# A layer norm moved from VectorE to ScalarE in a scan-and-experts kernel on one core

## The chip, the cores and the metric

One core of one Trainium2 chip runs the whole program. The metric is device time in microseconds (us) of one execution. Three runs of the kernel before took 1238.6, 1241.31 and 1241.8 us; the median is 1241.31 us.

## The reference

For each of 32 sequences of 256 tokens of width 128 the reference computes

- `h = layernorm(x) * (1 + ca) + sa`, where `sa`, `ca`, `ga` and the like come from a small conditioning product;
- a selective scan on `h`: a projection, a causal convolution of 4 taps, `silu`, `dt`, and 256 steps of `state = clip(state * exp(dt * A) + dt * B * x, -10, 10)`, `y = C . state`; then `o = y * silu(z) @ out_w + out_b + h`, a layer norm of `o` with `ln_g` and `ln_beta`, and `x = x + ga * that`. This norm of `o`, `(o - mean) / sqrt(var + 1e-5)`, is what the change touches;
- a layer norm of the new `x`, a router that picks 2 of 8 experts for each token, the experts (`gelu(h Wu) Wd`), a shared expert beside them, and `x = x + gb * (shared + experts)`.

## The kernel before, in words

**Rounds.** The 256 time steps are cut into 16 chunks of 16 steps (`T = 16`, `CH = 16`); a chunk holds 512 tokens, four tiles of 128. The loop `macros(body)` goes over rounds c = -2 to 15, and each engine writes its part of a round as a list of steps k = 0 to 15. In a round the stages work on different chunks: `norm` on chunk c+2, `prep` on c+1, `scan` on c, `post` (output projection, norm of `o`, second norm) on c-1, `ffn` (routing and experts) on c-2 and `moe` (bringing the expert results home) on c-3. So `post` is in the loop for rounds 1 to 15, `moe` for rounds 3 to 15, and `norm` until round 13. The last chunk's `post` and the last two chunks' experts stand behind the loop, in code of their own.

**The scan sets the beat.** In every step VectorE runs `decay_state` (L1052), which multiplies the decays that TensorE has transposed into PSUM by the state, and, at the end of the step, `clip_state` (L1061), each in two halves. TensorE adds the inputs in between (`add_inputs`, L1456), reads out (L1475) and turns the next decays (`turn_decays`, L1436), which waits for `clip_state` half by half. All other work of VectorE in a step stands between `decay_state` and `clip_state` or behind the latter, in program order. TensorE places its other products (experts L1586 and L1543, projections, transposes L1482) between those of the scan.

**The order around the change.** No planner is at work: each engine's order is the order of the `if k == ...` blocks. On GpSimd a round goes: at k = 3, when VectorE has written the places of the tokens (`place`, L1278), eight indirect DMAs that scatter rows to the experts (L603); at k = 5 an add (L613); at k = 6 eight indirect DMAs that gather the results, `gather(q, 0)` and `gather(q, 1)`, four tiles each (L554); at k = 7 `inverse_root`, two small instructions on 4 columns (L531 adds epsilon, L533 is the power of -0.5), for the norm of `o`; at k = 9 an add on `base` (L631); at k = 10 scale, shift and residual of `o` (L638, L641, L648), then `inverse_root` for the first norm, chunk c+2 (the same lines, 5 columns), then half of `b_rows` (`b_tile`, L543, 1024 columns); at k = 11 scale and shift of `h` (L659, L662), which wait for VectorE.

On VectorE: at k = 8 `moments(o, ...)` (L977, L980) gives mean and variance; at k = 9, between `decay_state` and `clip_state`, it waits for the root and runs `normalise` (L985) on the four tiles of `o`; at k = 10 `moments(x_in, ...)`, at k = 11 `normalise` of `h` (L985, five tiles), behind the root of that norm; at k = 12 and 13 the same for the third norm. `normalise` is one `tensor_scalar` of 128x128 for each tile, subtract the mean, multiply by the root, and it adds one to its semaphore (`on_done` for `o`), for which GpSimd waits ahead of L638.

On ScalarE at k = 8 to 11: copies of transposed expert inputs (`keep_slots`, L803), gelus (L795), at k = 10 a table load for exponentials (L769) and then decays (L783), and copies of expert results (L811). At k = 1 it runs an `Identity` with bias (L837), at k = 3 four `Silu` of 128x128 with bias (L851), at k = 14 a plain copy (L901). SP issues the loads of weights and slots.

Of the kernel before, what the change touches and what calls it, by code (L numbers as in the profile page):

```python
# [26 lines left out]
ALU = mybir.AluOpType  # L27
ACT = mybir.ActivationFunctionType

NB, L, D, N, K = 32, 256, 128, 32, 4  # L30
F, E, MOD = 256, 8, 6
P = 128
T = 16
TOK = T * NB
NT = TOK // P
# [12 lines left out]
BATCHES, PER = 4, 4  # L48
TILES = (2 * TOK - E) // P + E
# [49 lines left out]
def active(stage, c):  # L99

    return 0 <= c - LAG[stage] < CH
# [45 lines left out]
def adaln_block(nc, x, in_w, in_b, conv_w, conv_b, a_log, b_w, b_b, c_w, c_b, dt_w, dt_b, out_w, out_b,  # L147
                ln_g, ln_beta, wg, w_ffn, c_t, wmod, out, slots_in, slots_out):
    ctx = ExitStack()
    with ctx:  # L150
        def sb(name, shape, dt=F32):
            return ctx.enter_context(nc.sbuf_tensor(name, shape, dt))
# [4 lines left out]
        def sem(name):  # L157
            return ctx.enter_context(nc.semaphore(name))
# [66 lines left out]
        o = sb("o", [P, NT, D])  # L225
        bn2 = sb("bn2", [P, NT, 6])
        mv2 = sb("mv2", [P, NT, 2])
        ve2 = sb("ve2", [P, NT])
        rstd2 = sb("rstd2", [P, NT])
        x_res = sb("x_res", [P, NT, D])  # L230
        x2 = sb("x2", [P, NT, D])
        bn3 = sb("bn3", [P, NT, 6])
# [56 lines left out]
        set_up = sem("set_up")  # L289
# [34 lines left out]
        ve2_done = sem("ve2_done")  # L324
        rstd2_done = sem("rstd2_done")
        on_done = sem("on_done")
        x2_step = sem("x2_step")
        mv3_done = sem("mv3_done")
        ve3_done = sem("ve3_done")
# [170 lines left out]
            store_out(q + 2)  # L500
            sp.wait_ge(stored, MOVES * CH)

        CONSTS = 3 + 1 + 3
        CLIPPED = 3 + 1 + 5 + E + 2 + E * PER + TILES + 1

        @block.gpsimd
        def _(pool):
# [20 lines left out]
            def inverse_root(var, ve, rstd, n, mv_done, ve_done, rstd_done, q, per):  # L528

                pool.wait_ge(mv_done, per * (q + 1))  # L530
                nc.gpsimd.tensor_tensor(ve[:, :], var, eps_t[:, 0:1].broadcast_to([P, n]), ALU.add).then_inc(ve_done, 1)  # L531
                pool.wait_ge(ve_done, q + 1)
                nc.gpsimd.tensor_tensor(rstd[:, :], ve[:, :], minus_half[:, 0:1].broadcast_to([P, n]),  # L533
                                        ALU.pow).then_inc(rstd_done, 1)
# [13 lines left out]
                if i == 1:  # L548
                    last.then_inc(rows_done[half], 1)

            def gather(q, i):

                for j in range(NT):
                    nc.gpsimd.indirect_dma_start(  # L554
                        yg[:, i, j, :], None, slots_out[q % 2][:, :],
                        bass.IndirectOffsetOnAxis(ap=place[:, q % 2, i * NT + j:i * NT + j + 1], axis=0))\
                      .then_inc(gathered, 16)

            def body(c):
                norm, prep, scan, post, ffn, moe = (active(s, c) for s in STAGES)  # L560
                later = not isinstance(c, int)
                for k in range(T):
# [3 lines left out]
                    if k == 1 and prep:  # L566

                        q = c + 1
# [3 lines left out]
                        n = (K + K) * q  # L572
# [18 lines left out]
                    if k == 3 and ffn:  # L591

                        q = c - 2
# [13 lines left out]
                    if k == 5 and prep:  # L607

                        q = c + 1
# [5 lines left out]
                    if k == 6 and moe:  # L615

                        q = c - 3
                        pool.wait_ge(yo_stored[0], 32 * (q + 1))
                        pool.wait_ge(yo_stored[1], 32 * (q + 1))
                        if q >= 1:  # L620
                            pool.wait_ge(final_step, 2 * q)
                        gather(q, 0)
                        gather(q, 1)
                    if k == 7 and post:
                        q = c - 1
                        inverse_root(mv2[:, :, 1], ve2, rstd2, NT, mv2_done, ve2_done, rstd2_done, q, NT)
                    if k == 9 and ffn:
                        q = c - 2
                        pool.wait_ge(x2_step, 3 * (q + 1))
                        pool.wait_ge(base_step, 2 * q + 1)  # L630
                        nc.gpsimd.tensor_tensor(base[:, q % 2, :, :], base[:, q % 2, :, :], x2[:, :, :],  # L631
                                                ALU.add).then_inc(base_step, 1)
                    if k == 10:
                        if post:

                            q = c - 1
# [16 lines left out]
                    if k == 11 and norm:  # L653

                        q = c + 2
# [8 lines left out]
                    if k == 11 and prep:  # L664
                        q = c + 1
# [4 lines left out]
                    if k == 12 and post:  # L670
                        q = c - 1
# [3 lines left out]
                    if k == 13:  # L675
                        if post:

                            q = c - 1
# [6 lines left out]
                    if k == 15 and moe:  # L685

                        q = c - 3
# [11 lines left out]
            q = CH - 1  # L699
# [53 lines left out]
        def _(act):  # L753
# [43 lines left out]
            def keep_slots(m, c):  # L797

                full(f"turnx{m}", c)
                n = up_place(m, c)  # L800
                if n >= 1:
                    act.wait_ge(up_done[FT - 1], n)
                nc.scalar.activation(xg_t[:, 0:SIZES[m] * P], work[:, 0:SIZES[m] * P], ACT.Copy).then_inc(work_read, 1)  # L803
# [17 lines left out]
            def body(c):  # L821
                norm, prep, scan, post, ffn, moe = (active(s, c) for s in STAGES)
                for k in range(T):
                    if k == 0 and post:
                        q = c - 1
# [7 lines left out]
                    if k == 1 and prep:  # L833
                        full("xc", c)
                        if c >= 0:
                            act.wait_ge(conv_step, 2 * K * (c + 1))
                        nc.scalar.activation(xc[:, 2 * NB:2 * NB + TOK], work[:, :], ACT.Identity,  # L837
                                             bias=in_b_sb[:, 0:1]).then_inc(work_read, 1)
# [4 lines left out]
                    if k == 3 and prep:  # L843

                        q = c + 1
# [10 lines left out]
                    if k == 4 and prep:  # L856

                        q = c + 1
                        full("z", c)
                        if q >= 2:  # L860
# [3 lines left out]
                                             bias=in_b_sb[:, 1:2]).then_inc(work_read, 1)  # L864
                    if k == 5 and prep:

                        q = c + 1
# [7 lines left out]
                    if k == 7 and ffn:  # L875
                        q = c - 2
# [4 lines left out]
                    if k == 9 and ffn:  # L881
                        gelu(0, c)
                        keep_slots(1, c)
                    if k == 10 and ffn:
                        gelu(1, c)
                    if k == 11 and ffn:
# [60 lines left out]
        def _(dve):  # L947
# [8 lines left out]
            nc.vector.memset(edge[:, 0, CH - 1:CH], 0.0).then_inc(set_up, 1)  # L956
            nc.vector.memset(eps_t[:, :], EPS).then_inc(set_up, 1)
            nc.vector.memset(minus_half[:, :], -0.5).then_inc(set_up, 1)
            nc.vector.memset(zero_t[:, :], 0.0).then_inc(set_up, 1)
            nc.vector.memset(xc[:, 0:2 * NB], 0.0).then_inc(set_up, 1)  # L960
            nc.vector.memset(state[:, 1, :], 0.0).then_inc(set_up, 1)
# [1 line left out]
                nc.vector.memset(iota_e[:, 0, e:e + 1], float(e)).then_inc(set_up, 1)  # L963
            nc.vector.memset(hot[:, TAKES * NT, :], 0.0).then_inc(set_up, 1)
            nc.vector.memset(limits[:, :, :, :], FAR).then_inc(set_up, 1)
            n = 3 + 1 + 5 + E + 2
            dve.wait_ge(set_up, n)
            for e in range(1, E + 1):
                for i in range(PER):
# [12 lines left out]
            def normalise(dst, src, mv, rstd, tiles, done):  # L982

                for j in range(tiles):
                    nc.vector.tensor_scalar(dst[:, j, :], src[:, j, :], mv[:, j, 0:1], rstd[:, j:j + 1],  # L985
                                            ALU.subtract, ALU.mult).then_inc(done, 1)
# [77 lines left out]
            def body(c):  # L1064
                norm, prep, scan, post, ffn, moe = (active(s, c) for s in STAGES)
                for k in range(T):
# [11 lines left out]
                    if k == 5 and prep:  # L1078
                        q = c + 1
# [5 lines left out]
                    if k == 6 and prep:  # L1085
                        q = c + 1
# [5 lines left out]
                    if k == 6 and post:  # L1092

                        q = c - 1
# [7 lines left out]
                    if k == 7 and prep:  # L1102
                        q = c + 1
# [11 lines left out]
                    if k == 8 and ffn:  # L1115

                        q = c - 2
# [4 lines left out]
                                                gate_b[:, :, :].broadcast_to([P, NT, D]), ALU.mult).then_inc(base_step, 1)  # L1122
                        dve.wait_ge(base_step, 2 * q + 1)
                        nc.vector.sem_inc(work_read, 1)
                    if k == 9 and post:
                        q = c - 1
                        dve.wait_ge(rstd2_done, q + 1)
                        normalise(o, o, mv2, rstd2, NT, on_done)
                    if k == 10 and norm and c > -2:
                        dve.wait_ge(x_loaded, LOADS * (c + 3))  # L1130
                        moments(x_in, bn1, mv1, NT + 1, mv1_done)
                    if k == 11 and norm and c > -2:
                        q = c + 2
# [5 lines left out]
                    if k == 12 and post:  # L1139
                        q = c - 1  # L1140
                        dve.wait_ge(x2_step, 3 * (q + 1))
                        moments(x2, bn3, mv3, NT, mv3_done)
                    if k == 13 and post:
                        q = c - 1
# [22 lines left out]
                    if k == 1 and prep:  # L1167

                        q = c + 1
# [7 lines left out]
                    if k == 2 and post:  # L1177
                        q = c - 1
# [181 lines left out]
            q = CH - 1  # L1360
# [360 lines left out]
```

## Time and profile before

| what | value |
|---|---|
| runs, median (lowest to highest) | 1241.31 us (1238.6 to 1241.8) |
| the profiled execution: own time | 1244.29 us |
| its span | 1242.6 us, 36174 instructions |
| TensorE products | 1138.6 us busy, 92% |
| TensorE weight loads | 899.2 us, 72% |
| VectorE | 1000.9 us, 81% |
| ScalarE | 814.6 us, 66% |
| GpSimd | 784.8 us, 63% |
| granted TensorE clock, mean | 0.988 of full speed |

The profile is of one execution. Busy times overlap between engines. The issue of DMAs counts as busy on GpSimd only for the indirect ones. The span leaves out what lies before the first and behind the last instruction, 1.7 us. The granted clock is given as a share of 2.4 GHz, so that 0.50 is the lower level, 1.2 GHz.

### The profile page before, as it was taken

Reading aid. Unit: us, or ns where it says so; the run is one execution under the profiler, and the core shown is the slowest. Engines: PE = TensorE matmul, PEld = TensorE weight load, DVE = VectorE, ACT = ScalarE, POOL = GpSimd, SP = SyncE. Lnnn points to the kernel's source line nnn. Section 1 sums busy time; section 2 is a strip of 40 time slices with the busy share of each in tenths; the row PEclk is TensorE's granted clock in tenths of the full one; section 3 lists DMA queues with packets and bytes.
Section 4 is the critical chain, followed back from the end, with each engine's and each line's share of the span. In section 5 each row is a group of like instructions: output and inputs, shape, how many; then the busy total and the mean of one; then the engine's idle time right before and its main releaser. Section 6 shows DMA issues by size and latency. Waiting matters only on the chain.

```text
span 1242.6 us, 36174 instructions
## 1 busy us (share of the span) xinstructions
PE 1138.6 (92%) x13748; PEld 899.2 (72%) x13748; DVE 1000.9 (81%) x2536; ACT 814.6 (66%) x1654; POOL 784.8 (63%) x715
## 2 busy tenths in 40 slices
PE   2398989999999999999999989999999999999998
PEld 1176666878778687878778777877868787777876
DVE  4278889898988889797988879888888989787753
ACT  1674837776777777676667757677776767664432
POOL 2634365678686767677686767867676777636350
PEclk9999989999999999999999989999999999999999
DMA  4000003325143443424243432424443332424600
GB/s 124 18 2 11 2 19 102 111 67 158 51 142 105 135 113 122 114 76 133 71 135 112 133 104 76 147 60 131 118 135 104 124 113 72 126 72 135 184 23 14
DMA packets 129341, 117.83 MB, mean 95 GB/s; under 512 B 13712, under 2 KB 97424, under 8 KB 129168
## 3 DMA queue, kind: packets, MB, share of 16 engines
q1 hardware_dynamic: 120704, 100.14, 26.8%
q0 software_dynamic: 7168, 14.69, 3.8%
q8 instruction: 109, 1.79, 0.6%
q10 hardware_dynamic: 1296, 0.68, 0.3%
q14 instruction: 64, 0.52, 0.1%
HBM read 88.20 MB, written 27.26 MB: 93 GB/s over the span
## 4 chain that ended last, share of the span: by engine, by line
PE 54%; POOL 18%; DVE 13%; issue 10%; ACT 2%; SPq 0%; DMA 0%; DVEq 0%; POOLq 0%; ACTq 0%
PE scan_ps L1436 12%; PE scan_ps L1456 10%; POOL yg L554 7%; POOL slots_in L603 7%; PE up_ps L1586 7%; PE work L1543 7%; PE y_ps L1475 6%; PE work L1482 4%; DVE scan_ps L1052 3%; PE scan_ps L1645 3%; DVE state L1061 2%; PE work L1504 1%; PE scan_ps L1630 1%; PE up_ps L1630 1%; POOL h_res L613 1%
## 5 line engine op out<-in xcount | busy, mean ns | idle before, releaser
L783 ACT ACTIVATE decay<-dt,neg_a 128x256 f32<-128x256 f32 x1024 | 425.2, 498 | 1.1 <-DVE dt L1091 0.5
L1052 DVE TENSOR_TENSOR scan_ps<-scan_ps,state 128x512 f32<-128x512 f32 x512 | 332.5, 693 | 62.7 <-PE scan_ps L1436 59.9
L1061 DVE TENSOR_SCALAR state<-scan_ps 128x512 f32<-128x512 f32 x512 | 328.8, 683 | 66.7 <-PE scan_ps L1456 64.0
L1436 PE MATMUL scan_ps<-ident,decay 128*128 128x128 f32 x2048 | 300.9, 285 | 47.4 <-DVE state L1061 39.6
L1436 PEld LDWEIGHTS scan_ps<-ident,decay 128*128 128x128 f32 x2048 | 227.3, 143 | 105.9 <-DVE state L1061 81.9
L1456 PEld LDWEIGHTS scan_ps<-dtx_tok,b_rows 32*128 32x128 f32 x4096 | 168.6, 187 | 82.3 <-DVE scan_ps L1052 59.7
L1456 PE MATMUL scan_ps<-dtx_tok,b_rows 32*128 32x128 f32 x4096 | 220.2, 298 | 8.6 <-DVE scan_ps L1052 8.5
L1475 PE MATMUL y_ps<-state,c_diag 128*32 128x128 f32 x4096 | 165.5, 279 | 0.0
L603 POOL DMA_INDIRECT slots_in<-h,place x112 | 111.2, 993 | 69.1 <-issue 43.9
L795 ACT ACTIVATE hid<-up_ps 128x512 f32<-128x512 f32 (+1 forms) x140 | 77.7, 575 | 86.2 <-PE up_ps L1586 64.1
L543 POOL TENSOR_TENSOR b_rows<-b_tok,row_mask 128x1024 f32<-128x1024 f32 x64 | 121.4, 1909 | 18.7 <-PE scan_ps L1456 18.7
L554 POOL DMA_INDIRECT yg<-slots_out,place x112 | 106.7, 953 | 39.4 <-issue 33.3
L1475 PEld LDWEIGHTS y_ps<-state,c_diag 128*32 128x32 f32 x4096 | 96.6, 109 | 31.0 <-issue 0.5
L1586 PE MATMUL up_ps<-xg_t,w_batch 128*128 128x128 f32 x840 | 110.7, 287 | 0.4 <-issue 0.3
L1586 PEld LDWEIGHTS up_ps<-xg_t,w_batch 128*128 128x128 f32 x840 | 105.0, 203 | 3.3 <-issue 3.2
L1543 PE MATMUL work<-w_batch,hid 128*128 128x128 f32 x840 | 105.3, 278 | 0.0
L1543 PEld LDWEIGHTS work<-w_batch,hid 128*128 128x128 f32 x840 | 98.1, 192 | 1.6 <-issue 0.2
L803 ACT ACTIVATE xg_t<-work 128x512 f32<-128x512 f32 (+1 forms) x56 | 31.9, 571 | 100.3 <-PE work L1482 71.7
L690 POOL TENSOR_TENSOR yg<-yg,gate_b 128x512 f32<-128x512 f32 x13 | 16.7, 1281 | 81.1 <-DVE yg L1303 81.1
L769 ACT ACT_TABLE_LOAD x52 | 66.7, 1283 | 0.9
L586 POOL TENSOR_TENSOR cv<-cv,scratch 128x512 f32<-128x512 f32 x48 | 61.0, 1271 | 3.8
L531 POOL TENSOR_TENSOR ve<-mv,eps_t 128x4 f32<-128x4 f32 (+1 forms) x48 | 9.8, 203 | 74.4 <-DVE mv L980 63.8
(188 smaller groups left out, 1548.7 us busy)
## 6 DMA issues: line engine op xcount, KB each, us to landing
w_batch<-in_w_ffn SPq DMA_DIRECT2D x210, 256.0 KB
xg<-slots_in SPq DMA_DIRECT2D x42, 256.0 KB
slots_out<-yo SPq DMA_DIRECT2D x42, 256.0 KB, 3.2
x_in<-in_x SPq DMA_DIRECT2D x64, 64.0 KB, 2.3
x_res<-in_x SPq DMA_DIRECT2D x64, 64.0 KB, 3.2
out_y<-base SPq DMA_DIRECT2D x64, 64.0 KB, 1.8
xg<-slots_in SPq DMA_DIRECT2D x14, 192.0 KB
slots_out<-yo SPq DMA_DIRECT2D x14, 192.0 KB, 2.1
```

What stands on the lines that cost most here:

```text
L543: last = nc.gpsimd.tensor_tensor(b_rows[:, j, :, :, :], b_tok[:, j, :].unsqueeze(1).unsqueeze(3).broadcast_to([P, ROWS // BQ, N, BQ]), row ...
L554: nc.gpsimd.indirect_dma_start(yg[:, i, j, :], None, slots_out[q % 2][:, :], bass.IndirectOffsetOnAxis(ap=place[:, q % 2, i * NT + j:i * N ...
L603: nc.gpsimd.indirect_dma_start(slots_in[q % 2][:, :], bass.IndirectOffsetOnAxis(ap=place[:, q % 2, i * NT + j:i * NT + j + 1], axis=0), h2 ...
L783: nc.scalar.activation(decay[:, groups, n, :], dt[:, q % 2, tokens].rearrange("p (g b) -> p g b", b=BQ), ACT.Exp, scale=neg_a[:, n:n + 1]) ...
L795: nc.scalar.activation(hid[:, n % HBUF, f, 0:width], up_ps[f][:, 0:width], ACT.Gelu).then_inc(gelu_done[f], 1)
L1052: nc.vector.tensor_tensor(half_of(i), half_of(i), rows_of_state(k + 1, i), ALU.mult).then_inc(decayed, 1)
L1061: nc.vector.tensor_scalar(rows_of_state(k, i), half_of(i), -CLIP, CLIP, ALU.max, ALU.min).then_inc(state_done, 1)
L1436: last = nc.tensor.matmul(scan_ps[:, g // 2, g % 2 * D:(g % 2 + 1) * D], decay[:, at // BQ, :, :].rearrange("p n b -> p (n b)"), ident[:, ...
L1456: last = nc.tensor.matmul(scan_ps[:, g // 2, g % 2 * D:(g % 2 + 1) * D], b_rows[strip, j, at // BQ, :, :].rearrange("p n b -> p (n b)"), d ...
L1475: last = nc.tensor.matmul(y_ps[rows(tile), k // SPT, :], blocks[:, at:at + NB], state[:, k % 2, g * D:(g + 1) * D], start=(place == 0), st ...
L1543: last = nc.tensor.matmul(work[:, u * D:(u + 1) * D], hid[:, n % HBUF, f, u * P:(u + 1) * P], w[:, F + f * D:F + (f + 1) * D], start=(f == ...
L1586: last = nc.tensor.matmul(up_ps[f][:, u * P:(u + 1) * P], w_batch[:, m % 2, u, f * P:(f + 1) * P], xg_t[:, u * P:(u + 1) * P], start=True, ...
```

## The change: the norm of o on ScalarE as scale and bias

In the rounds of the loop (chunks 0 to 14; the last chunk, behind the loop, keeps the old form) the four `normalise` instructions on `o` leave VectorE. ScalarE runs `Identity(rstd * o + centre)` in their place, at k = 9 behind `keep_slots(1)`. GpSimd makes `centre = mean * (-rstd)` with two more instructions on 4 columns behind the root. The second half of `gather(q, 1)`, two of the eight gathers, moves from k = 6 to k = 8, behind the root.

```diff
+        minus_rstd = sb("minus_rstd", [P, NT])
+        centre = sb("centre", [P, NT])
+        minus_one = sb("minus_one", [P, 1])
...
+        centre_step = sem("centre_step")
...
-            def gather(q, i):
-
-                for j in range(NT):
+            def gather(q, i, tiles=range(NT)):
+
+                for j in tiles:
...
                         gather(q, 0)
-                        gather(q, 1)
+                        gather(q, 1, range(0, NT // 2))
                     if k == 7 and post:
                         q = c - 1
                         inverse_root(mv2[:, :, 1], ve2, rstd2, NT, mv2_done, ve2_done, rstd2_done, q, NT)
+                        pool.wait_ge(rstd2_done, q + 1)
+                        nc.gpsimd.tensor_tensor(minus_rstd[:, :], rstd2[:, :], minus_one[:, 0:1].broadcast_to([P, NT]),
+                                                ALU.mult).then_inc(centre_step, 1)
+                        pool.wait_ge(centre_step, 2 * q + 1)
+                        nc.gpsimd.tensor_tensor(centre[:, :], mv2[:, :, 0], minus_rstd[:, :], ALU.mult).then_inc(centre_step, 1)
+                    if k == 8 and moe:
+                        gather(c - 3, 1, range(NT // 2, NT))
...
+                    if k == 9 and post:
+                        q = c - 1
+                        act.wait_ge(centre_step, 2 * (q + 1))
+                        for j in range(NT):
+                            nc.scalar.activation(o[:, j, :], o[:, j, :], ACT.Identity, bias=centre[:, j:j + 1],
+                                                 scale=rstd2[:, j:j + 1]).then_inc(on_done, 1)
...
-                    if k == 9 and post:
-                        q = c - 1
-                        dve.wait_ge(rstd2_done, q + 1)
-                        normalise(o, o, mv2, rstd2, NT, on_done)
```

## Rows read from the trace of the kernel before

**Rows 1.** The page's section 4, the chain that ended last, shares by engine.

```profile
PE 54%; POOL 18%; DVE 13%; issue 10%; ACT 2%; SPq 0%; DMA 0%; DVEq 0%; POOLq 0%; ACTq 0%
```

**Rows 2.** Waits of VectorE: in total, times, longest.

```profile
DVE o L985 <- POOL rstd L533: 26.8, 14, 3.3
```

**Rows 3.** Timeline of VectorE in round 10: start us, us, engine, line.

```profile
782.42 0.38 DVE L980 BATCH_NORM_AGGREGATE mv<-bn 128x2 f32<-128x6 f32 x4
...
788.17 2.08 DVE L985 TENSOR_SCALAR o<-o,mv,rstd 128x128 f32<-128x128 f32 x4 [1.84 <-POOL rstd L533]
...
797.50 1.41 DVE L985 TENSOR_SCALAR h<-x_in,mv,rstd 128x128 f32<-128x128 f32 x5
799.17 1.29 DVE L1061 TENSOR_SCALAR state<-scan_ps 128x512 f32<-128x512 f32 x2 [0.27 <-PE scan_ps L1456]
```

**Rows 4.** Timeline of GpSimd in round 10.

```profile
783.34 0.94 POOL L554 DMA_INDIRECT yg<-slots_out,place  x1 [0.30 <-issue]
...
785.84 0.94 POOL L554 DMA_INDIRECT yg<-slots_out,place  x1 [0.30 <-issue]
786.79 0.22 POOL L531 TENSOR_TENSOR ve<-mv,eps_t 128x4 f32<-128x4 f32 x1
...
788.12 1.26 POOL L631 TENSOR_TENSOR base<-base,x 128x512 f32<-128x512 f32 x1
790.33 1.27 POOL L638 TENSOR_TENSOR o<-o,gate_g 128x512 f32<-128x512 f32 x1 [0.94 <-DVE o L985]
...
794.73 1.18 POOL L533 TENSOR_TENSOR rstd<-ve,minus_half 128x5 f32<-128x5 f32 x1
795.89 1.91 POOL L543 TENSOR_TENSOR b_rows<-b_tok,row_mask 128x1024 f32<-128x1024 f32 x1
```

**Rows 5.** Timeline of VectorE in round 2, with no gathers on GpSimd.

```profile
220.06 1.10 DVE L985 TENSOR_SCALAR o<-o,mv,rstd 128x128 f32<-128x128 f32 x4
```

**Rows 6.** Timeline of TensorE in rounds 10, 14 and 15.

```profile
790.90 1.26 PE L1436 MATMUL scan_ps<-ident,decay 128*128 128x128 f32 x8 [1.69 <-DVE state L1061]
...
1071.53 1.42 PE L1436 MATMUL scan_ps<-ident,decay 128*128 128x128 f32 x8 [1.71 <-DVE state L1061]
...
1141.01 1.25 PE L1436 MATMUL scan_ps<-ident,decay 128*128 128x128 f32 x8 [0.95 <-DVE state L1061]
```

**Rows 7.** Timeline of ScalarE in round 10.

```profile
766.00 1.28 ACT L851 ACTIVATE xs<-cv,conv_b_sb 128x128 f32<-128x128 f32 x4
...
789.25 0.60 ACT L803 ACTIVATE xg_t<-work 128x512 f32<-128x512 f32 x1 [0.23 <-PE work L1482]
```

**Rows 8.** Groups by line, ScalarE: busy us, mean ns, idle before them.

```profile
L795 ACT ACT_TABLE_LOAD x42 | 53.9, 1283 | 0.7
...
L837 ACT ACTIVATE xc<-work,in_b_sb 128x512 f32<-128x512 f32 x16 | 10.8, 678 | 3.8 <-PE work L1504 3.8
...
L901 ACT ACTIVATE h_t<-work 128x512 f32<-128x512 f32 x15 | 9.0, 597 | 22.3 <-PE work L1482 22.3
```

**Rows 9.** The norm of h behind its root, timelines of GpSimd and VectorE, round -1.

```profile
47.13 1.90 POOL L543 TENSOR_TENSOR b_rows<-b_tok,row_mask 128x1024 f32<-128x1024 f32 x1
...
47.19 2.95 DVE L985 TENSOR_SCALAR h<-x_in,mv,rstd 128x128 f32<-128x128 f32 x5 [1.20 <-POOL rstd L533]
```

**Rows 10.** The chain that ended last, round 10: start us, us.

```profile
800.31 0.87 PE scan_ps L1436 x8
```

**Rows 11.** Windows, round 6: length, PE, PEld, DVE, ACT, POOL, PEclk, DMA, GB/s.

```profile
502.60:505.60 3.00, 3.00 (x16) 3.00 (x15) 2.33 (x7) 0.00 (x0) 2.84 (x3) 0.50 0.02 4
```

**Rows 12.** Timeline of VectorE: the norm of o in rounds 5 and 6.

```profile
429.70 2.08 DVE L985 TENSOR_SCALAR o<-o,mv,rstd 128x128 f32<-128x128 f32 x4 [1.56 <-POOL rstd L533]
...
499.58 2.08 DVE L985 TENSOR_SCALAR o<-o,mv,rstd 128x128 f32<-128x128 f32 x4 [1.85 <-POOL rstd L533]
```

**Rows 13.** The chain in round 9, between two gathers.

```profile
703.77 2.09 issue
```

More of the change, by code:

```diff
@@ L501, in _ @@
             sp.wait_ge(stored, MOVES * CH)
-        CONSTS = 3 + 1 + 3
-        CLIPPED = 3 + 1 + 5 + E + 2 + E * PER + TILES + 1
+        CONSTS = 3 + 1 + 4
+        CLIPPED = 3 + 1 + 6 + E + 2 + E * PER + TILES + 1
         @block.gpsimd
@@ L958, in _ @@
             nc.vector.memset(minus_half[:, :], -0.5).then_inc(set_up, 1)
+            nc.vector.memset(minus_one[:, :], -1.0).then_inc(set_up, 1)
             nc.vector.memset(zero_t[:, :], 0.0).then_inc(set_up, 1)
@@ L965, in _ @@
             nc.vector.memset(limits[:, :, :, :], FAR).then_inc(set_up, 1)
-            n = 3 + 1 + 5 + E + 2
+            n = 3 + 1 + 6 + E + 2
             dve.wait_ge(set_up, n)
```

## The prediction

> **What bounds the kernel now.** I read the chain of waits first: half of it is TensorE, but 18% is GpSimd and 13% VectorE [rows 1]. An engine that is idle a third of the time stands on the chain, so I looked for where it gets there. The waits of VectorE show one: 14 times the norm of o waited for GpSimd's root, 26.8 us in all [rows 2]. The timelines of round 10, typical of rounds 3 to 15 in which the eight gathers run, show how. Mean and variance of o are there at 782.80 [rows 3], but GpSimd issues gathers until 786.78 and only then makes the root [rows 4]. VectorE starts at 788.17, and its four instructions take 2.08 us instead of the 1.10 us of round 2 [rows 3, 5]: GpSimd began its add on base 0.05 us before [rows 4], and VectorE's first instruction stands until that ends. TensorE sits idle for 1.69 us, until the state of this step is clipped [rows 6]. Behind that it is busy until the next round, and a norm of h follows at k = 11 with no wait at all [rows 3].
>
> **The wait at k = 9: a gain.** The four instructions leave VectorE, so the clip of step 9 waits for TensorE alone. TensorE's idle 1.69 us go, and part of the 0.38 us by which transposes fed half by half (1.25 us) outlast those that find all ready (0.87 us) [rows 6, 10]: the scan runs ahead by about 1.9 us. In rounds 14 and 15, which have no norm of h, this stays won: 1.9 us and, with 0.95 us of idle time, 1.2 us [rows 6]. In round 1 VectorE itself is the bound and saves part of 1.10 us, I take 0.8 (between 0 and 1.1); round 2 is bound by TensorE, 0.
>
> **GpSimd: hidden.** It now issues six gathers (until 784.28), then the root (1.33 us from L531 to L631, until 785.6), two multiplications of 4 columns. The nearest row is the addition of 4 columns, 0.22 us, with 0.08 us between dependent ones; they are ready at 786.2. If each cost as much as the power, some 1.05 us, it would be 787.9. Two gathers (1.25 us apart, 0.16 us to start) end at 788.6, the add on base at 789.8 [rows 4]. What hides all that is that GpSimd waits for the norm anyway, next point; 1.6 us of cover are left, so the upper price just fits. The later half of the gathers is needed only at k = 14.
>
> **ScalarE: the norm comes later.** Its program puts it behind the gelu of the first batch and the copy of the second, which ends at 789.85 (0.09 us less for the overlap of neighbours) [rows 7]. Four 128x128 instructions with one operand by partition take 1.28 us [rows 7]. Ours have two such operands; the nearest rows for one more are the `Identity` with bias, 678 ns, against the copy of the same size, 597 ns [rows 8], so 0.08 us each: 1.60 us, between 1.28 (the second is free) and 1.9 (no overlap). The norm is done at 791.36, and L638 starts at 791.44 instead of 790.33 [rows 4]: 1.11 us later, though the scan is now 1.9 us ahead. A rule of the Trainium skill speaks against this move: the page "ScalarE: Activation LUTs", section "Rules for kernel authors", gives additions and multiplications to VectorE. By the rows VectorE does it in 1.10 us when nothing locks it and in 2.08 us here, so against the locked time ScalarE wins 0.5 us, and by the rule's view, against the free time, it loses 0.5 us; on the sum neither acts, since the start of ScalarE's turn counts more.
>
> **The next wait: k = 11.** GpSimd's order behind L638 is fixed: scale, shift, residual, then the root of the norm of h, ready 5.58 us behind the start of L638 (790.33 to 795.91 [rows 4]), so at 797.02. VectorE, ahead by 1.9 us, is at this norm at 795.6 instead of 797.50, and waits 1.4 us. Then it starts together with `b_rows`, which follows that root on GpSimd with no wait and takes 1.91 us [rows 4]. The same meeting happened once in the trace, at 47.13: there the five instructions took 2.95 us instead of 1.41 [rows 9, 3]. So the norm ends at 797.06 + 2.95 = 800.01. From the end of a norm to TensorE's next transposes it is 0.65 us (790.25 to 790.90), so 800.66 instead of 800.31, and, fed half by half, they take 1.25 instead of 0.87 us [rows 6, 10]: 0.74 us later than before. Everything behind (up to the next places at k = 3, from which GpSimd's gathers start) moves with it. The norm of h runs in rounds 3 to 13 under gathers, 11 times: +8.1 us. With ScalarE at 1.28 us it is +0.42, at 1.9 us +1.04 each, so +4.6 to +11.4.
>
> **The clock.** Behind the idle time at k = 9, TensorE was granted 0.50 of its clock, 1.2 instead of 2.4 GHz, in rounds 6, 7, 8, 9 and 14 and not in the other eight (round 6 stands for them [rows 11]). From round 5 to 6 the norm of o lies 69.88 us later; from 6 to 10 it takes 288.59 us, which is 9.07 more than four times that, of which 1.79 is a gather issued late [rows 12, 3, 13] (2.09 instead of 0.30). So four drops cost 7.3 us, 1.8 each. With the change the idle time stands at k = 11, and is longer: TensorE is done with what doesn't need the clipped state at 800.31 - 1.9 = 798.4, and goes on at 800.66, so 2.3 us. I take five drops for the four in the rounds with a norm of h, +1.7, and none in round 14, -1.8. Bounds: none (-7.3) and all eleven (+12.5).
>
> **Sum**: -0.8 (round 1) - 1.9 - 1.8 (round 14) - 1.2 (round 15) + 8.1 + 1.7 = +4.1 us against the profiled execution's own 1244.29 us (span 1242.6 and 1.7 around it), so 1248.4. That execution lay 3.0 us above the median of the runs, 1241.31; I take the same off: **1245.5 us**. The measurement can tell about 0.3%, 3.7 us, from no change.
>
> **Rivals.**
>
> 1. The lock at k = 11 doesn't strike: VectorE gets in first, or `b_rows` leaves it alone. Then the norm ends at 798.4, TensorE goes on at 799.1, 0.9 us earlier than before in each of 11 rounds (-9.5), its idle time is too short for a drop (-7.3), and -5.7 of rounds 1, 14 and 15: -22.5, so 1219. The point is who starts first within 0.05 us. For it: only the start decides. Against it: `b_rows` started first at 47.13 [rows 9], as the add on base did at 788.12 [rows 3, 4], and nothing stands between the root and `b_rows`. The Trainium skill says, on the page "SBUF — State Buffer", section "SBUF: two separate sides", that of GpSimd and a VectorE instruction on both ports the one that starts first holds the shared ports for its whole length; by that rule this rival is a matter of order alone, and the rows agree (0.98 us lost to the add, 1.54 to `b_rows`).
> 2. The wait moves as forecast, but no drop of the clock follows it: +8.1 - 5.7 - 7.3 = -4.9, so 1236.5, a little faster. For it: eight of the 13 rounds with such a wait had no drop. Against it: the new idle time is longer.
> 3. The drops follow in all 11 rounds: +8.1 - 5.7 + 12.5 = +14.9, so 1256. For it: once a drop had come it came in four rounds running. By the sum above, with five drops, the change is just slower than can be told from none; each further one adds 1.8.
> 4. The change isn't what it says: `Identity` behind the gelus needs a table load of 1.28 us [rows 8] at k = 9, the norm ends so much later, and 11 rounds add 14 us to the sum: 1259.5. Against it: the `Copy` of L803 stands right behind gelus with no load ahead of it [rows 7], and `Identity` at L837 has none of its own [rows 8].
>
> **How the numbers follow.** Forecast 0.52, its own range 1239 to 1251 by the price of ScalarE and by two drops more or less; rival 1 0.08, rival 2 0.14, rival 3 0.20, rival 4 0.03, others 0.03. Faster by over 0.3%: rival 1, most of rival 2 and 0.02 of the forecast, 0.20. Within: the forecast's lower half, 0.24, and the rest, 0.12: 0.36. Slower: 0.44. The range, 1234 to 1257, leaves out rivals 1 and 4 and the edges of 2 and 3.
>
> **What would show it.** VectorE's wait for the root of o is gone, and a wait of about 1.4 us ahead of the norm of h stands in rounds 3 to 13, whose first instruction takes 1.8 to 1.9 us and whose five take 2.9. GpSimd waits for ScalarE ahead of L638 by some 1.6 us, and starts it 1.5 to 1.6 us behind the second copy of expert inputs on ScalarE. TensorE's longest idle time stands at k = 11, about 2.3 us, and the low clock follows it. A round without a drop is 70.6 us instead of 69.9. I am wrong if `b_rows` and the norm of h run side by side without loss, if the norm on ScalarE ends before 790.3 on this time scale (a root and copy that come earlier than I read), or if some wait in round c grows that starts from the moved gathers.

## The result and the profile after

| | before | after |
|---|---|---|
| runs, median | 1239.95 us (1238.29 to 1241.8, 4 runs) | 1253.49 us (1252.11 to 1256.84, 4 runs) |
| the profiled execution: own time, span | 1244.29, 1242.6 us | 1252.64, 1250.9 us |
| granted clock, mean | 0.988 | 0.980 |
| VectorE, ScalarE, GpSimd busy | 1000.9, 814.6, 784.8 us | 992.8, 837.6, 792.7 us |

The ratio is 1.0113 (95% interval 1.0085 to 1.014): against these four runs of the kernel before, the change costs about 14 us. The kernel before was run again beside the experiments, with medians of 1242.8 us (17 runs), 1242.58 us (28) and 1241.91 us (9), and against these the changed kernel lies some 11 to 12 us higher. The prediction was slower, 1245.5 us, between 1234 and 1257. The two profiled executions lie only 8.3 us apart; the sums below are made against those. The ratio of each experiment is against the kernel before in the same session.

The waits of VectorE and GpSimd in the changed kernel (in total, times, longest). VectorE's wait for the root of o [rows 2] is gone from the loop (one of 2.8 us is left behind it, where the last chunk keeps the old form). Its wait for the root of h has grown, from 2.7 us in 3 places to this, and GpSimd's wait for ScalarE has come:

```profile
DVE h L1003 <- POOL rstd L537: 18.5, 15, 1.3
...
POOL o L649 <- ACT o L899: 26.7, 15, 5.5
```

The timelines of round 10 of the changed kernel, first ScalarE (start us, us):

```profile
795.64 0.60 ACT L814 ACTIVATE xg_t<-work 128x512 f32<-128x512 f32 x1 [0.23 <-PE work L1496]
796.14 1.64 ACT L899 ACTIVATE o<-o,centre,rstd 128x128 f32<-128x128 f32 x4
```

GpSimd:

```profile
792.38 0.20 POOL L635 TENSOR_TENSOR centre<-mv,minus_rstd 128x4 f32<-128x4 f32 x1
...
795.03 1.29 POOL L642 TENSOR_TENSOR base<-base,x 128x512 f32<-128x512 f32 x1
797.85 1.27 POOL L649 TENSOR_TENSOR o<-o,gate_g 128x512 f32<-128x512 f32 x1 [1.53 <-ACT o L899]
...
802.07 1.20 POOL L537 TENSOR_TENSOR rstd<-ve,minus_half 128x5 f32<-128x5 f32 x1
803.26 1.90 POOL L547 TENSOR_TENSOR b_rows<-b_tok,row_mask 128x1024 f32<-128x1024 f32 x1
```

VectorE:

```profile
803.31 2.96 DVE L1003 TENSOR_SCALAR h<-x_in,mv,rstd 128x128 f32<-128x128 f32 x5 [1.32 <-POOL rstd L537]
```

TensorE:

```profile
804.06 0.66 PE L1496 MATMUL work<-ident,xg 128*128 128x128 f32 x4
806.93 1.81 PE L1450 MATMUL scan_ps<-ident,decay 128*128 128x128 f32 x8 [2.22 <-DVE state L1079]
808.53 2.92 PE L1557 MATMUL work<-w_batch,hid 128*128 128x128 f32 x16
```

Read them in this order. `centre` is ready at 792.58, but ScalarE turns to the norm only behind its copy, at 796.14, and is done at 797.78. GpSimd has waited for it 1.53 us and goes on at 797.85. The root of the norm of h is ready at 803.27, `b_rows` starts at 803.26, VectorE at 803.31, and its five instructions take 2.96 us; the first of them lies beside the whole of `b_rows`. TensorE, done at 804.72, stands for 2.22 us, and what it does next is slow: the transposes take 1.81 us where fed by halves they took 1.25 us [rows 6], 16 products 2.92 us. The windows behind the wait (length, PE, PEld, DVE, ACT, POOL, PEclk, DMA, GB/s) show why, against two of round 8, the one round from 3 to 13 with no low clock (the wait ends there at 664.51 us, here at 806.93):

```profile
662.00:665.00 3.00, 0.79 (x7) 0.47 (x5) 3.00 (x7) 2.67 (x7) 1.81 (x2) 1.00 0.88 309
665.00:668.00 3.00, 3.00 (x38) 2.77 (x36) 2.50 (x11) 1.13 (x3) 2.92 (x3) 1.00 0.09 31
...
805.70:808.70 3.00, 1.77 (x9) 1.73 (x10) 2.47 (x6) 2.43 (x7) 2.27 (x2) 0.74 0.56 182
808.70:811.70 3.00, 3.00 (x25) 2.88 (x27) 1.85 (x9) 0.21 (x1) 2.90 (x4) 0.69 0.00 0
```

A mean of 0.74 and of 0.69 is a part of the stretch at the lower level, 1.2 GHz. In the changed kernel the low clock begins within 0.6 us of the end of the wait at k = 11 in ten of the rounds 3 to 13. In round 8, and in round 2, TensorE waits as long (2.21 and 2.19 us) and no low clock comes.

**Where the time went, by rounds.** The cast of the places (k = 3) marks a round in each kernel. In the trace of before:

```profile
198.31 0.17 DVE L1278 CAST place<-place_f 128x8 uint32<-128x8 f32 x1
266.21 0.17 DVE L1278 CAST place<-place_f 128x8 uint32<-128x8 f32 x1
...
1045.11 0.17 DVE L1278 CAST place<-place_f 128x8 uint32<-128x8 f32 x1
1115.94 0.17 DVE L1278 CAST place<-place_f 128x8 uint32<-128x8 f32 x1
```

and of after:

```profile
199.42 0.17 DVE L1292 CAST place<-place_f 128x8 uint32<-128x8 f32 x1
269.81 0.17 DVE L1292 CAST place<-place_f 128x8 uint32<-128x8 f32 x1
...
1058.19 0.17 DVE L1292 CAST place<-place_f 128x8 uint32<-128x8 f32 x1
1125.53 0.17 DVE L1292 CAST place<-place_f 128x8 uint32<-128x8 f32 x1
```

| stretch | before | after | difference | forecast |
|---|---|---|---|---|
| start to round 2 | 198.31 | 199.42 | +1.1 | -0.8 |
| round 2 to 3 | 67.90 | 70.39 | +2.5 | 0 |
| round 3 to 14, eleven rounds | 778.90 | 788.38 | +9.5 | +9.8 |
| round 14 to 15 | 70.83 | 67.34 | -3.5 | -3.7 |
| the rest of the span | 126.66 | 125.37 | -1.3 | -1.2 |
| sum | 1242.6 | 1250.9 | +8.3 | +4.1 |

### The profile page after: what moved, and what is told of

The parts are those of the page before. It is cut to its first block, busy times and chain, and to the rows that moved or that the text cites. A ratio compares the mean times of both kernels' runs of the same rounds, so it can differ in the third digit from the quotient of the medians.

```text
span 1250.9 us, 36205 instructions
## 1 busy us (share of the span) xinstructions
PE 1143.8 (91%) x13748; PEld 906.9 (72%) x13748; DVE 992.8 (79%) x2477; ACT 837.6 (67%) x1714; POOL 792.7 (63%) x745
## 3 DMA queue, kind: packets, MB, share of 16 engines
q1 hardware_dynamic: 120704, 100.14, 26.9%
## 4 chain that ended last, share of the span: by engine, by line
PE 65%; DVE 16%; issue 7%; POOL 6%; ACT 4%; DVEq 1%; SPq 0%; DMA 0%; POOLq 0%; ACTq 0%
PE scan_ps L1450 18%; PE scan_ps L1470 12%; PE y_ps L1489 7%; PE work L1557 7%; PE up_ps L1600 6%; PE work L1496 5%; DVE state L1079 5%; DVE scan_ps L1070 3%; PE scan_ps L1659 3%; DVE h L1003 2%; ACT o L899 2%; POOL rstd L537 1%; PE scan_ps L1644 1%; PE up_ps L1644 1%; POOL o L652 1%
## 5 line engine op out<-in xcount | busy, mean ns | idle before, releaser
L1450 PE MATMUL scan_ps<-ident,decay 128*128 128x128 f32 x2048 | 307.0, 289 | 51.1 <-DVE state L1079 43.2
L1450 PEld LDWEIGHTS scan_ps<-ident,decay 128*128 128x128 f32 x2048 | 233.5, 146 | 108.2 <-DVE state L1079 83.8
L1557 PE MATMUL work<-w_batch,hid 128*128 128x128 f32 x840 | 111.5, 289 | 0.0
L1557 PEld LDWEIGHTS work<-w_batch,hid 128*128 128x128 f32 x840 | 106.3, 205 | 1.0 <-issue 0.2
L1600 PE MATMUL up_ps<-xg_t,w_batch 128*128 128x128 f32 x840 | 105.1, 278 | 0.0
L1600 PEld LDWEIGHTS up_ps<-xg_t,w_batch 128*128 128x128 f32 x840 | 98.1, 192 | 3.0 <-issue 2.2
L822 ACT ACTIVATE yo<-work 128x512 f32<-128x512 f32 (+1 forms) x42 | 23.6, 562 | 55.4 <-PE work L1557 55.4
```

The lines of the kernel that those rows point to most:

```text
L1450: last = nc.tensor.matmul(scan_ps[:, g // 2, g % 2 * D:(g % 2 + 1) * D], decay[:, at // BQ, :, :].rearrange("p n b -> p (n b)"), ident[:, ...
L1557: last = nc.tensor.matmul(work[:, u * D:(u + 1) * D], hid[:, n % HBUF, f, u * P:(u + 1) * P], w[:, F + f * D:F + (f + 1) * D], start=(f == ...
L1600: last = nc.tensor.matmul(up_ps[f][:, u * P:(u + 1) * P], w_batch[:, m % 2, u, f * P:(f + 1) * P], xg_t[:, u * P:(u + 1) * P], start=True, ...
```

## The experiments

Theory A: ScalarE's turn comes late, so that GpSimd's chain behind the norm, and with it the norm of h, is late and meets `b_rows`; TensorE's idle time then brings the low clock. Rivals: the moved gathers cost; ScalarE's 1.64 us cost wherever they stand; the low clock is a matter of its own. The norm that follows in time is called by its place: of o (k = 9), of h (k = 11), the third (k = 13).

**e1: only the gathers split.** The kernel before with

```diff
-                        gather(q, 1)
+                        gather(q, 1, range(0, NT // 2))
...
+                    if k == 8 and moe:
+                        gather(c - 3, 1, range(NT // 2, NT))
```

> The kernel before with only the gathers split (six at k = 6, two behind the root at k = 8); the norm of o stays on VectorE. Theory A (ScalarE's late turn delays L638, and the norm of h meets b_rows behind it): the root is there when VectorE comes, the norm of o takes 1.1 us unlocked, L638 starts 0.4 us earlier than before, the norm of h meets b_rows (2.5 to 2.9 us) but 0.8 us earlier than before in each round; TensorE's idle time at k = 9 is gone and with it the low clock: 1215 to 1225 us. Theory B (the moved gathers and their DMAs are what costs): slower than before, over 1245.

1215.77 us, ratio 0.9785 (0.9756 to 0.9813): the change had a part that gains 2%, and the rest of it took that back and more. The timelines of GpSimd and of VectorE in e1, at the norm of o and at the norm of h:

```profile
766.64 0.94 POOL L554 DMA_INDIRECT yg<-slots_out,place  x1 [0.30 <-issue]
767.60 0.21 POOL L531 TENSOR_TENSOR ve<-mv,eps_t 128x4 f32<-128x4 f32 x1
...
771.52 1.28 POOL L633 TENSOR_TENSOR base<-base,x 128x512 f32<-128x512 f32 x1
772.75 1.27 POOL L640 TENSOR_TENSOR o<-o,gate_g 128x512 f32<-128x512 f32 x1
```

```profile
769.55 1.11 DVE L987 TENSOR_SCALAR o<-o,mv,rstd 128x128 f32<-128x128 f32 x4
778.81 2.35 DVE L987 TENSOR_SCALAR h<-x_in,mv,rstd 128x128 f32<-128x128 f32 x5
```

In this round the norm of o neither waits nor is held up (1.11 instead of 2.08 us), and GpSimd goes from the add on base to the scaling of o with no gap. A round takes 68.4 us instead of 69.88. The norm of h still lies beside `b_rows` (2.35 us).

**e4: the changed kernel with all eight gathers ahead of the root**, the other half of the same question.

```diff
-                        gather(q, 1, range(0, NT // 2))
+                        gather(q, 1)
...
-                    if k == 8 and moe:
-                        gather(c - 3, 1, range(NT // 2, NT))
```

> The changed kernel with all eight gathers ahead of the root again. Theory A: centre is ready about 1 us before ScalarE's turn, and GpSimd waits for ScalarE by some 1.5 us anyway: no difference from the changed kernel, 1250 to 1256 us. Theory B (the split carries a loss or a gain of its own): over 3 us off.

1254.79 us, ratio 1.0094 (1.0063 to 1.0126), as the changed kernel. With the norm on ScalarE the split brings nothing, since ScalarE's turn comes later than the root either way. The moved gathers cost nothing.

**e3: ScalarE's norm ahead of the gelu.**

```diff
+                    if k == 9 and post:
...
+                            nc.scalar.activation(o[:, j, :], o[:, j, :], ACT.Identity, bias=centre[:, j:j + 1],
+                                                 scale=rstd2[:, j:j + 1]).then_inc(on_done, 1)
                     if k == 9 and ffn:
                         gelu(0, c)
                         keep_slots(1, c)
-                    if k == 9 and post:
...
```

> The changed kernel with ScalarE's norm of o ahead of the gelu of the first batch and the copy of the second. Theory A (its turn is late, not its length): it is done at about the time of the second gather, GpSimd no longer waits for it, L638 starts 1.6 us earlier; the norm of h still meets b_rows, but about 1.5 us earlier: 1215 to 1228 us. Theory B (1.64 us more on ScalarE cost wherever they stand, as the experts' copies and gelus come later): 1240 or more.

1228.77 us, ratio 0.9899 (0.9868 to 0.9929): 2% below the changed kernel, 1 us above theory A's range. The same 1.64 us of work cost far less in the earlier place. But e3 takes away more than the late turn: the norm of h, expected to meet `b_rows` still, doesn't wait in rounds 2 to 13 and takes 1.4 to 1.6 us instead of 2.96, and in these rounds one low clock is left (round 9). How much a late turn costs without that meeting is seen in s2 below. And 13 us are missing to e1, and TensorE's timeline of e3 has a new wait, for the copy that the norm now pushes back:

```profile
780.71 2.05 PE L1600 MATMUL up_ps<-xg_t,w_batch 128*128 128x128 f32 x16 [1.02 <-ACT xg_t L814]
```

So the rival has a part: in e3 the 1.64 us of ScalarE are paid in part by a wait of TensorE at k = 9.

**e2: `b_rows` out of the way of the norm of h**, in the changed kernel.

```diff
-                    if k == 10 and prep:
-                        b_tile(0, 0, c + 1)
...
+                    if k == 11 and prep:
+                        b_tile(0, 0, c + 1)
```

(behind the shift of h)

> The changed kernel with the first half of b_rows moved behind scale and shift of h at k = 11, so that nothing of GpSimd runs beside the norm of h. Theory A (the lock and the low clock behind TensorE's idle time carry the loss): the five instructions take 1.4 instead of 2.96 us, TensorE's idle time at k = 11 falls from 2.2 to about 0.6 us, no low clock behind it: some 3 us less in each of 11 or 12 rounds, 1215 to 1225 us. Theory B (ScalarE's 1.64 us and its late turn carry it): only the 1.5 us of the lock come back, 1235 to 1240.

1235.81 us, ratio 0.9949 (0.9929 to 0.9969). By its time that is theory B, but the profile has neither. VectorE in e2:

```profile
792.07 1.37 DVE L1003 TENSOR_SCALAR h<-x_in,mv,rstd 128x128 f32<-128x128 f32 x5 [1.31 <-POOL rstd L537]
...
801.10 2.70 DVE L1003 TENSOR_SCALAR h<-x,mv,rstd 128x128 f32<-128x128 f32 x4 [0.46 <-POOL rstd L537]
```

The norm of h is down to 1.37 us; the third norm now waits 0.46 us and takes 2.70 instead of 1.11, since `b_rows` came to lie beside that. The experiment had moved the meeting, not removed it.

**r1: both first instructions of `b_rows` behind the third norm**, in the changed kernel, **and r2: the same in e1.**

```diff
-                    if k == 10 and prep:
-                        b_tile(0, 0, c + 1)
...
-                    if k == 12 and prep:
-                        b_tile(0, 1, c + 1)
...
+                    if k == 13 and prep:
+                        b_tile(0, 0, c + 1)
+                        b_tile(0, 1, c + 1)
```

> The changed kernel with both first instructions of b_rows moved behind the third norm's scale and shift at k = 13, so that neither norm meets them (in e2 the first one met the norm at k = 13 instead, 2.7 for 1.1 us with 0.46 us of waiting). Theory A: the round of 70.0 us of e2 loses another 1.5 to 2 us: 1212 to 1222 us. Theory B (in e2 the rest of the loss was ScalarE's): as e2, 1232 to 1238.

> e1 (gathers split, norm of o on VectorE) with both instructions of b_rows at k = 13 too. The norm of h takes 1.4 instead of 2.1 to 3.0 us there, and TensorE waited for it by under 1 us: theory A gives 1202 to 1212 us. If TensorE's own work bounds the round by now, it stays at 1213 to 1217.

Both missed: 1250.66 us, ratio 1.0078 (1.0056 to 1.0099), and 1242.25, ratio 1.0005 (0.9987 to 1.0024), 26 us above e1. The norms are as short as expected, but in r1 VectorE and GpSimd do this at k = 14:

```profile
811.50 1.30 DVE L1252 TENSOR_SCALAR rt<-rt 128x4 f32<-128x4 f32 x1
812.84 0.18 DVE L1254 RECIPROCAL shares<-rt 128x4 f32<-128x4 f32 x1
813.05 1.61 DVE L1256 TENSOR_TENSOR shares<-rt,shares 128x4 f32<-128x4 f32 x1
```

```profile
810.86 3.78 POOL L547 TENSOR_TENSOR b_rows<-b_tok,row_mask 128x1024 f32<-128x1024 f32 x2
```

Two instructions on 4 columns, 0.16 us each elsewhere, take 1.30 and 1.61 us, each until one of the two instructions of `b_rows` ends (812.8 and 814.6). They stand between `decay_state` and `clip_state`, so TensorE waits for 1.7 us, and the low clock is back in nine rounds (in r2 in eleven). What these two lost was set by `b_rows` and not by their own length. The `RECIPROCAL` between them lies beside `b_rows` too and keeps its 0.18 us.

**s2 and s1: `b_rows` where little of VectorE's work waits for it**, in the changed kernel and in e1: the first at k = 12, the second behind the first weighing, while GpSimd waits for the second weighing anyway.

```diff
-                    if k == 10 and prep:
-                        b_tile(0, 0, c + 1)
...
                     if k == 12 and prep:
-                        b_tile(0, 1, c + 1)
+                        b_tile(0, 0, c + 1)
...
+                    if k == 14 and prep:
+                        if moe:
+                            pool.wait_ge(half_weighed, c - 2)
+                        b_tile(0, 1, c + 1)
```

> The changed kernel with the first instruction of b_rows at k = 12 and the second at k = 14 behind VectorE's first weighing of the gathered results, while GpSimd waits for the second (in e2 b_rows met the norm at k = 13, in r1 the two small instructions of the shares at k = 14). Theory A (whatever VectorE does meets b_rows pays, and the rest is TensorE's idle time with the low clock): the norm of h takes 1.4 us, nothing else grows by over 0.3 us, the round is about 68 to 68.8 us, 1212 to 1224 us in all. Theory B (ScalarE's late turn still costs by itself): TensorE stays idle for 0.6 us at k = 11, 1225 to 1236.

> e1 (gathers split, norm of o on VectorE) with b_rows placed as in s2. The norm of h takes 1.4 instead of 2.1 to 3.0 us: theory A 1202 to 1212 us, and below e1 in any case. If TensorE's own work bounds the round of e1, no change from 1215.8.

s2: 1217.33 us, ratio 0.9811 (0.9793 to 0.9829); a round takes 68.8 us. s1: 1208.23 us, ratio 0.9733 (0.9712 to 0.9753), the best of all, 34 us below the kernel before. The same move of `b_rows` is worth 3.0% to the changed kernel (1.0113 to 0.9811) and 0.5% to e1 (0.9785 to 0.9733). TensorE at k = 11 in s2:

```profile
779.80 1.25 PE L1452 MATMUL scan_ps<-ident,decay 128*128 128x128 f32 x8 [0.62 <-DVE state L1081]
```

0.62 us of idle time are left of 2.22, and no low clock follows it; VectorE still waits 1.32 us for the root of h, the part of theory B that is true. A meeting of 0.3 us is left too: the third norm starts inside `b_rows` and takes 1.37 instead of 1.11 us.

The changed kernel, e1, s2 and s1 together price the parts. With `b_rows` in its old place, ScalarE's norm costs 38 us against VectorE's (1253.49 against 1215.77 us), some 3%. With `b_rows` out of the way it costs 9 us, 0.8% (1217.33 against 1208.23, 68.8 against 67.9 us a round). So the late turn is dear because of the meeting that it brings about, and VectorE's norm stays the better one in both places.

**s3: e3 with this placing of `b_rows`.**

> e3 (ScalarE's norm ahead of the gelu) with b_rows placed as in s2. In e3 the norm of h took only 1.4 to 1.6 us, so little is left to win: 1222 to 1229 us. Over 4 us below e3 would say that b_rows cost something else there.

1223.64 us, ratio 0.9859 (0.984 to 0.9878), 5 us below e3, so `b_rows` did cost something else there. The profiled executions show where. The ordinary round is the same in both, 69.1 us. The places of round 2 come at 195.44 instead of 197.96 us: in rounds -1, 0 and 1 of e3 the norm of h meets `b_rows` (2.95, 1.85 and 2.03 us) and in s3 it doesn't (1.37 us each); the low clocks of this stretch differ too. And round 9 takes 70.31 instead of 72.33 us: e3 has a low clock there, s3 has none.

**e5: TensorE kept busy in its wait.** The changed kernel with the transposes of the third batch done three times, with no effect on the data:

```diff
-                    last = turn(lambda j: xg[:, m % 2, j, :], range(SIZES[m]))
+                    for _ in range(3 if m == 2 else 1):
+                        last = turn(lambda j: xg[:, m % 2, j, :], range(SIZES[m]))
```

> The changed kernel with the transposes of the third batch of expert inputs (k = 11) done three times over, some 1.2 us more of TensorE work in the 2.2 us in which it otherwise waits for the norm of h. Theory A (idle time of TensorE brings the low clock, and that costs some 1.3 us in ten rounds): the waits stay, the low clock is gone or nearly so, 1238 to 1242 us. Theory B (the low clock comes from something else, or costs nothing as other engines set the beat): 1252 to 1256 us, or more by the work added.

1240.48 us, ratio 0.9988 (0.9972 to 1.0003), against 1.0113: more work, 1.2% less time. TensorE and VectorE in e5:

```profile
794.87 1.53 PE L1496 MATMUL work<-ident,xg 128*128 128x128 f32 x12
797.74 1.25 PE L1450 MATMUL scan_ps<-ident,decay 128*128 128x128 f32 x8 [1.34 <-DVE state L1079]
```

```profile
794.13 2.96 DVE L1003 TENSOR_SCALAR h<-x_in,mv,rstd 128x128 f32<-128x128 f32 x5 [1.32 <-POOL rstd L537]
```

The wait and the lock of VectorE are those of the changed kernel, but TensorE stands for 1.34 instead of 2.22 us, no low clock follows in rounds 3 to 13, and a round takes 70.41 instead of 71.7 us. So a low clock costs 1.3 us, and the late norm with its lock 70.41 - 69.88 = 0.53 us a round. The changed kernel bears that out without the added work: its round 8, with no low clock, takes 70.75 us, that of e5 70.74. (e5 has one low clock behind these rounds, in round 14, after a wait of 1.00 us.)

**e8: the same at k = 9 in the kernel before** (`m == 1` in place of `m == 2`).

> The kernel before with the transposes of the second batch (k = 9) done three times over, in the 1.7 us in which TensorE waits for the norm of o. Theory A: its five low clocks in rounds 6 to 9 and 14 are gone, 7 to 9 us less if the copies are not late, 1232 to 1236 us. Theory B: no change, or up to 1.2 us more in each of 13 rounds.

1235.46 us, ratio 0.9951 (0.9935 to 0.9967). TensorE's waits at k = 9 are 0.6 to 0.8 us instead of 1.4 to 1.7 (1.48 instead of 3.12 in round 9), the five low clocks in rounds 6 to 9 and 14 are gone, and 6 us with them. (Its mean clock, 0.979, is low from a stretch at 0.50 from 17 to 68 us, in which TensorE is busy for 21.5 of 51.2 us. The places of round 2 come at 197.46 us all the same, before at 198.31.)

## Why the prediction was right in direction and short in size

- **The wait at k = 9**: as forecast. It is gone, and rounds 14 and 15, which have no norm of h, gained 3.5 and about 1.3 us (3.7 and 1.2 forecast). The 0.8 us of round 1 are not seen: e5, which is the changed kernel up to round 2 and has the low clocks of before there, has the places of round 2 at 198.15 us against 198.31, so 0.16 us.
- **GpSimd hidden**: right. The two multiplications take 0.20 us each, 1.53 us of cover were left (1.6 forecast), and e4 shows that neither they nor the gathers set the time.
- **ScalarE**: right to 0.04 us, 1.64 for the four instructions (1.60), and GpSimd went on 1.71 us behind the start of the norm, 1.13 us later in the round than before (1.11).
- **The next wait at k = 11**: right in mechanism. VectorE waited 1.32 us (1.4) and its five instructions took 2.96 us (2.95). The price was a little high, 0.53 us a round by e5, where the step had 0.74.
- **Round 2: the step that failed.** The prediction had "round 2 is bound by TensorE, 0", and "the norm of h runs in rounds 3 to 13 under gathers, 11 times". Round 2 has no gathers, but it has the gelus and copies that hold up ScalarE. GpSimd waited 5.46 us for the norm there:

```profile
226.39 1.27 POOL L649 TENSOR_TENSOR o<-o,gate_g 128x512 f32<-128x512 f32 x1 [5.46 <-ACT o L899]
...
231.82 2.96 DVE L1003 TENSOR_SCALAR h<-x_in,mv,rstd 128x128 f32<-128x128 f32 x5 [1.29 <-POOL rstd L537]
```

The norm of o ended 26.9 us behind the places, where before it had ended 22.9 us behind them (220.06 + 1.10 - 198.31 [rows 5]), and the norm of h waited and took 2.96 us as in the others: +2.5 us, with no low clock. The chain of the new wait goes through ScalarE, not through the gathers, and so it struck in round 2 as in the eleven others.
- **The clock: mis-sized, in count and in price.** Five low clocks were taken for rounds 3 to 13, there were ten. From the places of round 3 to those of round 14 e5 takes 774.8 us (268.53 to 1043.37) where the profile of after has 788.4: 13.5 us for ten low clocks, 1.3 to 1.4 each. The forecast's 1.8 was a mean over four, of which three cost 1.5 to 1.65 us; in the fourth, in round 9, the clock stood at the lower level twice as long. So the clock added 13.5 - 7.3 = 6.2 us in these rounds where the step had 1.7.
- **The size of the late norm.** Without the clock and the late gather [rows 13] the eleven rounds before take 778.9 - 7.3 - 1.8 = 769.8 us. The 774.8 us of e5 are 5.0 us more, where the step had 8.1. The 1.8 us of the late gather are won as well, a term that the sum didn't have: the trace of after has such a gather in round 9 too (1.63 us ahead of it instead of 0.30), but GpSimd waits for ScalarE there anyway, and TensorE's wait in that round is 2.20 us as in the others. Together 6.2 + 5.0 - 1.8 = 9.4, of 9.5 measured and 9.8 forecast: the errors cancel, and that is luck. Rival 3 had the count nearly right, and its time, 1256 us, is nearer to the measured one than the forecast's, but by 1.8 us for each low clock and without round 2. The forecast took more low clocks from a longer wait, and the wait's length alone doesn't give their number: waits of 1.7 us were followed by one in nine (r1) and eleven (r2) of 12 rounds, against five of 12 before and ten of 12 with 2.2 us. What decides it stays open.
- **The start.** A further low clock from 104 to 111 us makes +1.3 us (199.42 against 198.15 in e5, which lacks it). The change has no part in it: e1, which is the kernel before up to round 3, has it too.
- **From the profiled execution to the median.** Of the 8.0 us by which 1245.5 is short, 4.2 lie between the profiled executions, in the start (1.9) and in round 2 (2.5). The other 3.8 come from the 3.0 us taken off the profiled time, which the changed kernel didn't have: its profiled run, 1252.64 us, lay 0.85 below its median. The offset was no property of the kernel: in later sessions the median of the kernel before was 1241.91 to 1242.8 us.

What the prediction didn't look for is that the change was two changes. The split of the gathers alone removes the wait that it rests on, and with VectorE's norm it is worth 2%; the move to ScalarE cost that and 1% more. The forecast's own numbers had the first part: mean and variance at 782.80, the root at 785.6 with six gathers, VectorE there at 786.3.

## What to carry to other kernels

Before an operation is moved to an idle engine, look at where its turn comes in that engine's order, not at how much of the engine is free: here 1.64 us of work cost a chain behind it 1.1 us at first, since it stood behind a copy that came late. When VectorE is to wait for GpSimd's small result, look at what GpSimd starts next: in all 27 such waits of the kernels before and after in which GpSimd went straight on, its next instruction started 0.04 to 0.07 us ahead of VectorE's and held it up to its end. In r1 even 4 columns waited so. And follow the meeting when you move it: it stood at k = 11 in the changed kernel and went on to k = 13 in e2 and k = 14 in r1. When a change is made of parts, time each part alone.

## What the runs showed of the hardware that I had not expected

- Two VectorE instructions of 0.16 us took 1.30 and 1.61 us beside `b_rows` (r1), while the `RECIPROCAL` between them kept its 0.18 us, and `clip_state` and `decay_state`, whose source or first source is in PSUM, keep their 0.68 to 0.70 us beside it in every kernel. The Trainium skill ("SBUF — State Buffer", section "SBUF: two separate sides") has the shared pair as an exclusive lock for VectorE instructions in a 2-port mode or with two SBUF inputs. The trace agrees for the second of the two, a `tensor_tensor` with both inputs in SBUF; the 1.30 us were those of a `tensor_scalar` on 4 columns with one, and in which mode it ran no run shows.
- More work on TensorE made both kernels faster (1.2% in e5, 0.5% in e8): behind the waits that it shortened, 1.34 instead of 2.22 us and 0.6 to 0.8 instead of 1.4 to 1.7, no low clock followed. Before, the low clock came in 5 of 13 rounds; after, in 10 of the 12 rounds with a 2.2 us wait.
- A low clock need not cost anything: e8 ran at 0.50 from 17 to 68 us, with TensorE busy for less than half of it, and lost nothing by it. So the mean clock says little of the time: the kernel before took 1237.04 us at a mean of 0.972 and 1248.23 us at 0.985.
